# Third tile's rounding, row loads and paddings reordered at the entry of the expert stage

**Trace summary.** The page is one execution under the profiler, slowest core; times in us unless marked ns, Lnnn a source line. Parts: engine busy times, 40 slices in busy tenths (PEclk is TensorE's granted clock), DMA queues, the critical chain, the costliest instruction groups (busy, mean ns, idle before and its releaser), DMA issues.

```text
span 601.1 us, 14291 instructions
## 1 busy us (share of the span) xinstructions
PE 546.2 (91%) x3900; PEld 418.2 (70%) x3901; DVE 465.3 (77%) x1277; ACT 285.0 (47%) x521; POOL 184.2 (31%) x162
## 2 busy tenths in 40 slices
PE   6999999687774779999999999999999999998992
PEld 5777777587772647776777777777777777775771
DVE  6899996899999677867777777867777777866671
ACT  3999899364364223434443433434343443433340
POOL 4000000007778763232232423223242323324222
PEclk9999999876776789999999999999999999999897
DMA  7957721768864875545554443535344343425110
GB/s 302 405 215 291 273 102 72 247 206 251 291 246 158 264 204 110 111 76 87 74 85 75 66 81 69 83 72 87 72 76 84 62 78 53 73 47 72 26 28 0
DMA packets 68490, 79.30 MB, mean 132 GB/s; under 512 B 42849, under 2 KB 54881, under 8 KB 66273
## 3 DMA queue, kind: packets, MB, share of 16 engines
q1 hardware_dynamic: 55152, 61.47, 34.7%
q0 software_dynamic: 13296, 17.32, 16.5%
HBM read 41.26 MB, written 29.11 MB: 117 GB/s over the span
## 4 chain that ended last, share of the span: by engine, by line
PE 77%; DVE 14%; DMA 3%; issue 3%; ACT 1%; SPq 1%; POOL 0%; DVEq 0%; ACTq 0%; POOLq 0%
PE ps L1595 31%; PE ps L1617 19%; PE ps L1619 10%; PE ps L1437 5%; PE ps L1445 5%; PE ps L1455 5%; DMA zin<-zsplit 2%; DVE bn_st L827 2%; PE ps L1417 2%; DVE x L1156 2%; DVE ps L1142 1%; DVE newton L782 1%; DVE w_split L820 1%; DVE wts L782 1%; PE ps L1433 1%
## 5 line engine op out<-in xcount | busy, mean ns | idle before, releaser
L1595 PE MATMUL ps<-zin,w_split 128*128 128x256 f16 (+1 forms) x1872 | 202.5, 268 | 11.6 <-DMA zin<-zsplit 11.1
L1595 PEld LDWEIGHTS ps<-zin,w_split 128*128 x1872 | 174.5, 100 | 35.6 <-issue 13.6
L563 POOL DMA_INDIRECT out<-wkv_sb,meta x71 | 110.6, 1558 | 261.8 <-ACT wkv_sb L749 248.9
L1617 PE MATMUL ps<-w_split,hhi 128*128 x568 | 171.2, 379 | 2.2 <-DVE yv L1279 1.3
L728 ACT ACTIVATE hhi<-hx 128x512 f16<-128x512 f32 (+1 forms) x156 | 91.5, 592 | 132.2 <-DVE hx L1291 131.7
L1291 DVE SCALAR_TENSOR_TENSOR hx<-ps,l_scale,b_scaled 128x512 f32<-128x512 f32 (+1 forms) x156 | 106.2, 698 | 18.7 <-PE ps L1595 10.4
L1619 PE MATMUL ps<-w_split,hlo 128*128 x568 | 113.1, 273 | 0.0
L544 POOL DMA_INDIRECT rows_by_expert<-rows,idx x64 | 66.8, 1043 | 146.2 <-ACT rows L669 123.9
L1298 DVE SCALAR_TENSOR_TENSOR hlo<-hx,hhi 128x512 f16<-128x512 f32 (+1 forms) x156 | 99.5, 638 | 6.4 <-ACT hhi L728 0.3
L1619 PEld LDWEIGHTS ps<-w_split,hlo 128*128 128x128 f16 x568 | 55.6, 98 | 61.1
L749 ACT ACTIVATE wkv_sb<-yv,meta 128x256 f32<-128x256 f32 x71 | 36.1, 508 | 107.0 <-DVE yv L1279 101.1
(11 more groups left out here) (189 smaller groups left out, 554.0 us busy)
## 6 DMA issues: line engine op xcount, KB each, us to landing
w_split<-w SPq DMA_DIRECT2D x14, 1024.0 KB, 8.4
rin<-rows_by_expert SPq DMA_DIRECT2D x32, 272.0 KB, 2.7
x_ring<-x SPq DMA_DIRECT2D x16, 512.0 KB, 4.8
q_transposed<-qt_ring SPq DMA_DIRECT2D x8, 512.0 KB, 3.0
qt_ring<-q_transposed SPq DMA_DIRECT2D x8, 512.0 KB, 5.4
out<-x SPq DMA_DIRECT2D x8, 512.0 KB, 6.5
rows_by_expert<-pad_rows SPq DMA_DIRECT2D x9, 272.0 KB, 11.2
w_stage<-w SPq DMA_DIRECT2D x2, 1024.0 KB, 7.4
```

The lines of the kernel that those rows point to most:

```text
L563: g.indirect_dma_start(out=out, out_offset=bass.IndirectOffsetOnAxis(ap=meta[:, u, h, E:E + 1], axis=0), in_=y[:, u % 2, h], in_offset=Non ...
L1595: ins = t.matmul(ps[:, k, h * TS:h * TS + W].rearrange("p (a n) -> p a n", n=P), w, zin[:, u % 2, 0:halves(j), zz], start=(n == 0), stop=( ...
L1617: t.matmul(ps[:, 4 + h], hhi[u % 2][:, c, h * P:(h + 1) * P], both, start=(c == 0), stop=False)
```

**Timings so far.**

| what | value |
| --- | --- |
| time, median of 3 | 603.32 us (603.27 to 604.08) |
| the profiled execution's own time | 602.88 us |
| its span in the profile | 601.1 us |
| mean granted TensorE clock | 0.937 |
| TensorE matmuls busy | 546.2 us (91%) |
| VectorE busy | 465.3 us (77%) |
| ScalarE busy | 285.0 us (47%) |
| chain that ended last: TensorE | 77% of the span |
| chain that ended last: VectorE | 14% |
| chain that ended last: transfers | 3% |

**Reference program.**

```python
def _L0_ffn_ref(x, gate_w, w1, b1, w2, b2):
    gate_probs = softmax(xf @ gate_w.T)
    topk_scores, topk_idx = top_k(gate_probs, 2)
    topk_scores = topk_scores / sum(topk_scores)
    combine = zeros((T, 8)).at[arange(T)[:, None], topk_idx].set(topk_scores)
    h = relu(einsum('td,ehd->teh', xf, w1) + b1)            # 256 -> 1024, per expert
    expert_out = einsum('teh,edh->ted', h, w2) + b2         # 1024 -> 256
    return einsum('ted,te->td', expert_out, combine)

x = x + attention(layernorm(x))          # linear attention, 8 heads, elu(x) + 1
x = x + _L0_ffn_ref(layernorm(x), ...)
```

**Patch.** The program of SyncE issues the third and fourth row loads right after the first two transposing transfers, then the load of `b2`, and from there on in each slot first the transposing transfer and then the row load. The paddings of eight experts go out in three lots (3, 3, 2) behind the slots 5 to 7 instead of four lots of two behind the slots 4 to 7. ScalarE's rounding of the third tile moves into the hidden pieces of the first tile, ahead of its second piece; VectorE's half of it goes into the gate steps of the last group. VectorE's half for the first tile likewise goes among the steps of the group before. TensorE runs nine warming matmuls instead of two ahead of the first tile's layer 1, with one wait more.

```diff
--- before.py
+++ after.py
@@ -416,10 +416,6 @@
 
             def load_rows(i, u):
                 j = RING * i + u
-                if early(i, 1) and u == 2:
-                    sp.wait_ge(logit_psum, NG)
-                    sp.wait_ge(wlo, NW - 1)
-                    sp.dma_start(b2_sb[:].rearrange("p e c -> p (e c)"), b2.partition_broadcast(P)).then_inc(b2_in, 16)
                 r = sp.value_load(tile_row[0:1, dyn(j)], min_val=0, max_val=E * CAP)
                 if not early(i, 1):
 
@@ -467,6 +463,11 @@
 
             for k in range(2):
                 turn_rows(0, k)
+            for k in range(2, RING):
+                load_rows(0, k)
+            sp.wait_ge(logit_psum, NG)
+            sp.wait_ge(wlo, NW - 1)
+            sp.dma_start(b2_sb[:].rearrange("p e c -> p (e c)"), b2.partition_broadcast(P)).then_inc(b2_in, 16)
 
             def padding(experts):
                 sp.wait_ge(tab_steps, 1)
@@ -487,10 +488,13 @@
                 padding(range(6, E))
                 others()
 
-            staged(sp, NT, [(lambda i, u: None if early(RING * i + u, 2) else load_rows(i, u), 0), (turn_later, 3)],
-                   turn=RING, alike=PAIRS, head=FIRST,
-                   then={4: lambda: padding(range(2)), 5: lambda: padding(range(2, 4)),
-                         6: lambda: padding(range(4, 6)), 7: last_padding})
+            def load_later(i, u):
+                if not early(RING * i + u, RING):
+                    load_rows(i, u)
+
+
+            staged(sp, NT, [(turn_later, 3), (load_later, 0)], turn=RING, alike=PAIRS, head=FIRST,
+                   then={5: lambda: padding(range(3)), 6: lambda: padding(range(3, 6)), 7: last_padding})
 
 
         @block.gpsimd
@@ -722,6 +726,8 @@
                             act.wait_ge(x2_out[m], 8 * NG)
                     elif k == 0:
                         act.wait_ge(l2_psum, j - 1)
+                    if k == 1 and early(j, 1):
+                        split_hi(0, 2)
                     if k == 3 and early(j, 1):
 
                         gap((NG - 1) // 2, (NG - 1) % 2)
@@ -751,7 +757,7 @@
 
             def split_once(i, u):
 
-                if not early(RING * i + u, 2):
+                if not early(RING * i + u, 3):
                     split_hi(i, u)
 
             def singles(tiles):
@@ -1046,6 +1052,13 @@
                 elif k == 6:
                     hs(v.tensor_tensor, b1s[:], b1_sb[:], hscale[:].unsqueeze(2).broadcast_to([P, E, HC]), ALU.mult)
 
+            def split_lo(i, u):
+                j = RING * i + u
+                H = halves(j)
+                dve.wait_ge(zhi, j + 1)
+                v.tensor_tensor(zsplit[:, u % 2, 0:H, C:2 * C], rin[:, u, 0:H, 0:C].bitcast(F32),
+                                zsplit[:, u % 2, 0:H, 0:C], ALU.subtract).then_inc(zlo, 1)
+
 
             def first_step(k):
                 past, total = singles_past[:, 0:FIRST], sums[:, 0, 0:FIRST]
@@ -1126,6 +1139,8 @@
                         if k == 0:
                             dve.wait_ge(wscale, NB)
                         scale_step(k)
+                        if k == 16:
+                            split_lo(0, 0)
                     if not attend:
                         first_hidden(k)
 
@@ -1317,6 +1332,8 @@
                     scaled(0)
                 elif k == 3:
                     scaled(1)
+                elif k == 4:
+                    split_lo(0, 2)
                 elif k == 5:
                     lo_part(0)
                 elif k == 7:
@@ -1357,12 +1374,9 @@
                 lo_part(3)
                 beside(7)
 
-            def split_lo(i, u):
-                j = RING * i + u
-                H = halves(j)
-                dve.wait_ge(zhi, j + 1)
-                v.tensor_tensor(zsplit[:, u % 2, 0:H, C:2 * C], rin[:, u, 0:H, 0:C].bitcast(F32),
-                                zsplit[:, u % 2, 0:H, 0:C], ALU.subtract).then_inc(zlo, 1)
+            def split_later(i, u):
+                if not early(RING * i + u, 3):
+                    split_lo(i, u)
 
             def result(i, u):
                 e = expert_of(dve, "dve", RING * i + u)
@@ -1375,7 +1389,7 @@
                 for j in tiles:
                     expert_of(dve, "dve", PAIRS + j)
 
-            staged(dve, NT, [(split_lo, 0), (hidden, 1), (result, 2)], turn=RING, alike=PAIRS, head=FIRST,
+            staged(dve, NT, [(split_later, 0), (hidden, 1), (result, 2)], turn=RING, alike=PAIRS, head=FIRST,
                    second=[(lambda i, u: None, 0)],
                    then={0: last_row_numbers, FIRST - 3: lambda: singles(range(2)),
                          FIRST - 2: lambda: singles(range(2, 4)), FIRST - 1: lambda: singles(range(4, SINGLES))})
@@ -1580,8 +1594,9 @@
                 W = halves(j) * P
                 e = expert_of(pe, "pe", j)
                 if early(j, 1):
-                    keep_warm(warm, 4, 2)
+                    keep_warm(warm, 4, 9)
                     pe.wait_ge(wlo, NW - 1)
+                    pe.wait_ge(gate_steps, GS * (NG - 1))
                 pe.wait_ge(turned[u % 2], turns(i, u))
                 for k in range(4):
                     if not early(j, 1):
```

**Outcome.** Change in run time: -0.44%.

| | before | after |
| --- | --- | --- |
| median | 603.94 us (603.27 to 604.58, 8 runs) | 601.05 us (599.43 to 602.71, 8 runs) |
| ratio, 95% interval | | 0.9956 (0.9941 to 0.9971) |
| profiled execution's own time | 602.88 us | 601.54 us |
| its span | 601.1 us | 599.8 us |
| chain that ended last: TensorE, VectorE | 77%, 14% | 71%, 19% |

The change made the kernel faster by 0.44% by the ratio, which is 2.7 us; the medians lie 2.9 us apart; 4.7 us were forecast. A second comparison gave 0.9971 (0.9953 to 0.9988), 601.62 against 603.61 us. Of all executions told of here one came at a clearly lower mean granted clock (613.80 us at 0.899, the changed kernel with two warming matmuls); it is in that kernel's median of 603.00 us, which is 602.68 without it, but not in its ratio.

A forecast was written before the change was run, and what follows sets the result against it. TensorE was held limited at the expert entry by what reaches it, later by its own work; 4.15 + 1.7 = 5.8 us at most, capped at 3.2 or 4 to 5.5, taken as 4.7: 598.6 us, range 596.6 to 601.4.

The forecast's parts named there:

- The stall: TensorE ahead of the third tile at the expert entry: 4.15 us idle plus 1.7 us clock loss go, 5.8 us at most.
- the cap by the next tile's transfer: Fourth tile's transfer, following the first tile's result on VectorE, caps the gain: 3.2 us unmoved, 4 to 5.5 us moved.
- the gain was then held to be kept: After the fourth tile's transfer TensorE is nearly gapless, so the gain, taken as 4.7 us, lasts to the end.
- The warming: Seven added matmuls fit the 4.50 us idle before the first tile; if they lift its clock (2.9 us lost), it ends sooner.
- The price of the sooner rounding: Third tile's rounding on ScalarE and VectorE enters the chain feeding last ranking and hidden pieces, an estimated 1 us later.
- The strongest way to be slower: Third rows land late, VectorE stands some 6 us in the ranking chain, later work shifts: 605.0 us; slower 0.05.

**Why the gain came, and why it was smaller than forecast.**

The forecast was 598.6 us, a gain of 4.7; measured were 601.05 us, a gain of 2.9 between the medians and 2.7 by the ratio (0.9956, 0.9941 to 0.9971). The removed stall brought the third tile some 4.4 us sooner, and VectorE's chain to the next transfers, at 11.5 us for a tile against TensorE's 10.44, took back more than half of it.

**The stall was read rightly.** TensorE had waited 4.15 us for the third tile's transposing transfer, which stood behind two paddings in SyncE's queue, and then ran at a granted clock of 0.84 over 10.5 us, 1.7 us lost. Both went: after the change the third tile began with no wait, 4.39 us sooner in absolute time, and that stretch ran at 1.00. The Trainium skill, "Advanced Engine Details and Errata", section "Clock Domains", says that the array's clock is gated down when TensorE is idle; the traces agree in that 0.84 stood behind the stall and 1.00 where there was none.

**The step that failed: the cap by the next tile's transfer was sized at that one tile, and the gain was then held to be kept.** It was reckoned that the fourth tile's transfer, issued at 225.03 and 5.5 us in flight, would cap the gain at 3.2 us if it did not move, and at 4 to 5.5 if the clock moved it, after which TensorE would have next to no gaps; 4.7 was taken from the second of these. That the fourth tile's transfer follows the first tile's result on VectorE was right. But the clock did not move it: it went out at 225.15. Its flight was 4.5 us and not 5.5, so 3.85 us of the lead (by which a tile begins sooner than before) were left there. And the gain was not kept, as the same cap acted again at each of the next two tiles: at the fifth 2.73 us were left and at the sixth 1.68. Counted from the moment at which VectorE begins the second tile's hidden pieces, which takes the lateness of single executions out, the lead was 9.21 - 4.36 = 4.85 us at the third tile, 42.14 - 40.00 = 2.1 at the sixth, and 388.82 - 387.06 = 1.8 at the end.

**The main cause: once the stall is gone, VectorE's chain sets the pace up to the sixth tile.** In its program the rounding of a tile stands behind the hidden pieces and the result of earlier tiles, and the transposing transfer waits for that rounding. Timeline of VectorE after the change, from the result of the first tile to the rounding of the fourth:

```profile
222.08 0.48 DVE L1291 SCALAR_TENSOR_TENSOR yv<-ps,y_scale,b_sb 128x256 f32<-128x256 f32 x1
222.59 0.48 DVE L1294 SCALAR_TENSOR_TENSOR yv<-ps,y_scale,yv 128x256 f32<-128x256 f32 x1
224.28 0.69 DVE L1059 TENSOR_TENSOR zsplit<-rin,zsplit 128x512 f16<-128x512 f32 x1 [1.20 <-ACT zsplit L693]
```

After the result VectorE waits 1.20 us for ScalarE, which weighs the result first, then rounds, and only then can the transfer go (225.15). So the chain has ScalarE's weighing and rounding in it. TensorE's own work for a tile is 10.44 us (254.42 - 243.98 before), but with the lead it began tiles every 11.56 and 11.49 us (229.69, 241.25, 252.74). Three experiments show that this is the cause. With 5.0 us of VectorE work that nothing reads added in the tiles two to four, the kernel with the change took 605.42 us and the one without it 605.21: no gain was left to see in four executions of each, and the transfers of the fourth and fifth tile went out within 0.03 us of each other. With the roundings of the fourth to sixth tile moved ahead of the result and the weighing, the waits for transfers at these tiles vanished and the kernel took 597.36 us against 602.99, 5.6 us less (ratio 0.9913, 0.9888 to 0.9939); 2.55 us of this come after the moment named above (from it to the end 384.51 us, where the changed kernel took 387.06), the only part on which the moved roundings can act. And with the new order of SyncE alone, roundings and warming as before, the third and the sixth tile began as in the changed kernel (4.60 and 39.88 us from that moment, for 4.36 and 40.00), so the lost lead does not come from the moved roundings or the warming; its time was 602.28 against 602.99 (0.9992, 0.9975 to 1.0008).

**The warming gave part of the rest, and not in the way reckoned.** Nine warming matmuls were to raise the clock of the first tile, 2.9 us lost there, and so move everything. By the times they are worth something: with two in place of nine the changed kernel took 603.00 us, ratio 0.9990 (0.9972 to 1.0007), beside 601.62 with nine in the same comparison, 0.9971 (0.9953 to 0.9988). Put alone into the kernel before they gave 601.42 against 603.61, 0.9975 (0.9951 to 0.9998), with the stall of 3.53 us still there in its profiled execution. How they do it the traces do not show. From SyncE's first row loads of the stage VectorE reached the second tile after 24.14 us in the kernel before and after 24.26 with nine warming matmuls alone, at a granted clock of 0.77 and 0.76 over 12.5 us from the first tile's first matmul. In the changed kernel it took 24.03 and 23.48 us, at 0.89 and 0.86, and with two warming matmuls in it 23.44, at 0.86: no longer. Only in two other executions of the same program up to that point, the one with the next roundings moved and the one with VectorE work added behind it, did the clock come at once, 1.00 and 0.96, and VectorE arrived after 21.82 and 21.64 us.

So of the gain the traces put about 1.8 us to the removed stall; what is left, about 1 us, would be this sooner arrival, 0.1 to 2.5 us in four executions. That the nine matmuls make an early clock more frequent is likely but not shown. Nor do the parts add up to better than about 1 us: the two kernels with the new order and two warming matmuls (one the kernel before with that order alone, one the changed kernel) were timed at only 0.7 and 0.6 us below the kernel before, with intervals that reach down to 1.5 and 1.7, and in their traces the first row loads themselves went out 1.8 and 2.9 us later, for a reason that no run shows.

**The price of the sooner rounding was foreseen, but not what it takes back.** VectorE's rounding of the third tile in the ranking steps, with 0.60 us of waiting for ScalarE and 0.69 of work, was reckoned at an estimated 1 us and came to about that. In the changed kernel's profile the first tile's second hidden piece came 0.77 us sooner (203.25 for 204.02), with a granted clock of 0.87 for 0.77 over 198.5 to 211, and the third 0.39 later (206.34 for 205.95): that is a shift of 1.16 us, in which what had been won was lost. It bought next to nothing that the new order of SyncE had not already brought: with that order alone the third tile began without a wait too, and from VectorE's start on the second tile to the end the kernel took only 0.25 us longer (387.31 for 387.06).

**The strongest way to be slower did not happen.** It was feared that the third tile's rows would come late and hold VectorE in the ranking steps for some 6 us. They were there in time: VectorE waited 0.60 us, and the transfer went out at 205.81.

**What to carry to other kernels.**

When a wait on the bound engine is taken away, price the next two or three rounds of the loop and not the next one alone: find the chain that comes back to the same wait (here result, weighing, rounding, transfer) and compare its period with the bound engine's own, since a lead shrinks by the difference in each round. Count the places in two traces from a mark on the chain that will bind, not from the span's start; that took up to 2.9 us of lateness between executions (an entry at 188.14 to 191.08) out of a comparison over 2 us. Take a stage's clock from its own first instruction too: over a fixed stretch the kernel with SyncE's new order alone seemed to have 0.80 in the first tile, from its first matmul it had 0.87. And where an engine in program order feeds transfers for later tiles, put that small work ahead of work that is waited for less: here that was worth some 2.6 us more (2.55 us in the traces, 0.9956 to 0.9913 of the kernel before in the times).

**What the runs showed of the hardware.**

Nine warming matmuls of 3.1 to 3.8 us in all did not fix the clock of the work behind them: over 12.5 us from the first matmul of that work the granted clock was 1.00, 0.96, 0.86, 0.89 and 0.76 in five executions, with TensorE idle for 0.37, 0.45, 0.82, 1.76 and 1.92 us just before it. With two matmuls and 3.5 to 4.6 us of idling it was 0.77 in two executions of the old order of SyncE's program, and 0.87 and 0.86 in two of the new one; why is not shown. A wait of 3.27 us ahead of a tile was followed by 7.09 us for the 48 matmuls that take 5.40 without one, as one of 4.15 us was followed by 7.01. In the changed kernel with VectorE work added, a wait of 2.29 us between layer 1 of a tile and layer 2 of the tile before it was followed by a granted clock of 0.50 over 225.5 to 227.5. Waits of 0.7 to 1.9 us ahead of the fourth to sixth tile cost none of this.
